# A graph network on one core: the run-in and the layer borders rearranged, GpSimd's last unit spread over the last stage

### What is the reference?

```python
h = jnp.maximum(_layernorm(x, axis=-1), 0.0)
# first network, for each of 3 layers l, with x starting as h
si = x @ attn_w[l, :d]
sj = x @ attn_w[l, d:]
scores = si[:, :, None] + sj[:, None, :] + attn_b[l]
scores = jnp.where(scores >= 0, scores, 0.2 * scores)
scores = jnp.where(mask, scores, -jnp.inf)        # mask: adjacency with the diagonal
attn = jax.nn.softmax(scores, axis=-1)
agg = jnp.einsum('bij,bjd->bid', attn, x)
h = layernorm(x + agg, g1[l], beta1[l])
ff = jax.nn.gelu(h @ W1[l] + b1[l], approximate=False) @ W2[l] + b2[l]
x = layernorm(h + ff, g2[l], beta2[l])
# second network, on h = relu(layernorm(input + result))
Wh = jnp.einsum('bnf,fo->bno', h, W)
e = (Wh @ a1)[:, :, None] + (Wh @ a2)[:, None, :]
e = jnp.where(e > 0, e, ALPHA * e)
e = jnp.where(adj > 0, e, NEG_INF)
attention = jax.nn.softmax(e, axis=2)
kth = jax.lax.top_k(attention, 16)[0][:, :, -1:]
attention = jnp.where(attention < kth, 0.0, attention)
x = x + jax.nn.elu(jnp.einsum('bij,bjo->bio', attention, Wh))
```

### What was edited?

- Run-in: x of group 0 is loaded first; ScalarE instead of GpSimd makes the rounded copy of x for units 0 and 1; VectorE's order is rebuilt, with group 2's moments and mask after the first unit's transposed rows. TensorE transposes the identity into a free tile 45 and 12 times.
- The bias products of all three layers are done in the run-in, from copies of W1 that are loaded into unused slots of `state`, into a tile of their own.
- W2 of a layer is split inside the layer's first unit: ScalarE's part ahead of its fifth GELU, VectorE's between its sixth, seventh and eighth low parts. TensorE waits for all of it before the unit's first contraction.
- Last stage: the attention columns are made late in unit `UNITS - 2`, ScalarE normalises group 0 before the last unit's GELUs, and GpSimd enters the last stage's steps without doing the last unit's scaling, shift and addition first; these lie in steps 2, 3 and 4.

```diff
 
         block = ctx.enter_context(nc.Block())
 
-        def final_steps(eng, step):
-
-            step(0, 0)
-            step(1, 1)
-            with eng.Fori(0, GROUPS // 2 - 3) as i:
-                step(2 * i + 2, 0)
-                step(2 * i + 3, 1)
+        def final_steps(eng, step, peeled=2):
+
+            for k in range(peeled):
+                step(k, k % 2)
+            with eng.Fori(peeled // 2, GROUPS // 2 - 2) as i:
+                step(2 * i, 0)
+                step(2 * i + 1, 1)
             for k in range(GROUPS - 4, GROUPS):
                 step(k, k % 2)
 
...
@@ -334,23 +351,28 @@
                 sp.dma_start(vec[:, :, :, :].rearrange("p l v d -> p (l v d)")[:, at],
                              vectors[at].partition_broadcast(P)).then_inc(vec_loaded, DMA)
 
-            sp.dma_start(ident[:, :], diagonals[:, 0:P]).then_inc(const_loaded, DMA)
-            sp.dma_start(g_raw[:, 0, 0:P], diagonals[:, P:2 * P]).then_inc(const_loaded, DMA)
+            load_nodes(0)
+            sp.dma_start(ident[:, :], diagonals[:, 0:P]).then_inc(ident_loaded, DMA)
+            load_edges(0, adj_in_h_bias(0))
+            load_nodes(1)
+            load_vectors(0, 1)
+            sp.dma_start(ab_col[:, :], attn_b.partition_broadcast(P)).then_inc(const_loaded, DMA)
             sp.dma_start(b1_col[:, :], b1).then_inc(const_loaded, DMA)
-            sp.dma_start(ab_col[:, :], attn_b.partition_broadcast(P)).then_inc(const_loaded, DMA)
-            load_group(0, adj_in_h_bias(0))
-            load_vectors(0, 1)
-            load_group(1, adj_in_h_bias(1))
+            sp.dma_start(h[:, 0, 0:P], diagonals[:, P:2 * P]).then_inc(const_loaded, DMA)
             load_weights(0, 0)
             load_weights(0, 1)
-            sp.wait_ge(mask_made, 1)
-            load_group(2, adj_in_h_bias(2))
+            load_edges(1, adj_in_h_bias(1))
+            for l in range(1, LAYERS):
+                sp.dma_start(w1_copy(l), w1[l:l + 1, :, :].rearrange("l (k p) n -> p (l k) n", p=P)
+                             ).then_inc(w1_early[l - 1], DMA)
+            load_group(2, adj_in_state)
             store_mask(0)
             store_mask(1)
             load_weights(0, 2)
             load_weights(0, 3)
             load_vectors(1, LAYERS)
             sp.wait_ge(w_split, CHUNKS)
+            sp.wait_ge(bias_terms_done, LAYERS)
             load_group(3, adj_in_w_raw(3))
             load_group(4, adj_in_w_raw(4))
             store_mask(2)
...
@@ -524,15 +549,13 @@
                 feed_scale(l, t, relu_norm)
 
             relu_root(0)
-            attend(0, True)
             relu_root(1)
-            relu_root(2)
             pool.wait_ge(vec_loaded, DMA)
             fold_row_bias(0, 1)
             gather_scale(0, 0)
-            attend(1, True)
             pool.wait_ge(row_bias_set, 1)
             gather_bias(0, 0)
+            relu_root(2)
             pool.wait_ge(vec_loaded, 2 * DMA)
             fold_row_bias(1, LAYERS)
             last_shift = vec[:, LAYERS - 1, VEC.index("beta2"), :]
...
@@ -593,12 +616,21 @@
 
             def final_step(k, p):
 
+                at = k if isinstance(k, int) else None
                 wait_alone(pool, kept_done, k + 1)
-                if not (isinstance(k, int) and k == 0):
+                if at == 0:
+                    root(norm2_index(UNITS - 1))
+                if at == 2:
+                    scale_rows(last, UNITS - 1)
+                if at == 3:
+                    shift_rows(last, UNITS - 1)
+                if at == 4:
+                    add_input(GROUPS - 1)
+                if at != 0:
                     add_result(k - 1)
-                if not (isinstance(k, int) and k + 3 >= GROUPS):
+                if at is None or at + 3 < GROUPS:
                     final_mask(k + 3, 1 - p, 1 - p, (k + 3) // 2 + 2 if p else (k + 2) // 2)
-                if isinstance(k, int) and k == 1:
+                if at == 5:
                     relu_root(2 * GROUPS - 1)
 
             gather_scale(last, UNITS - 1)
...
@@ -608,14 +640,13 @@
             relu_root(2 * GROUPS - 4)
             final_mask(0, 0, 0, 1)
             scale_rows(last, UNITS - 2)
+            shift_rows(last, UNITS - 2)
             add_input(GROUPS - 2)
             final_mask(1, 1, 0, 2)
             relu_root(2 * GROUPS - 3)
             relu_root(2 * GROUPS - 2)
             final_mask(2, 0, 0, 3)
-            feed_scale(last, UNITS - 1)
-            add_input(GROUPS - 1)
-            final_steps(pool, final_step)
+            final_steps(pool, final_step, 6)
             add_result(GROUPS - 1)
 
 
...
@@ -637,11 +668,20 @@
             def enter(g):
                 relu_norm(g, lambda c: state_row(g, c), lambda c: state_row(g, c))
 
-            def edge_scores(u):
+            def attend(u):
+
+                act.wait_ge(relu_done, u + 1)
+                if u > 0:
+                    act.wait_ge(agg_done, u)
+                nc.scalar.activation(x_hi[:, :, :], state[:, u, :, :], ACT.Copy
+                                     ).then_inc(x_hi_done, 1)
+
+            def edge_scores(u, first=False):
+
                 act.wait_ge(scores_done, u + 1)
                 act.wait_ge(src_done, u + 1)
                 for b in (1, 0):
-                    if b == 0:
+                    if b == 0 and not first:
                         act.wait_ge(logits_done, GRAPHS * u + 1)
                     for c in range(b * NB, (b + 1) * NB):
                         ins = nc.scalar.activation(edges[:, c, :], s_ps[:, b * NB, :], ACT.Relu,
...
@@ -704,11 +744,15 @@
                 column = 0 if func is ACT.Exp else 1
                 nc.scalar.activation(table_out[:, column:column + 1], ident[:, 0:1], func)
 
-            def step(l, t, gathers=True, attends=True, w1_next=False, enters=False):
+            def step(l, t, gathers=True, attends=True, w1_next=False, enters=False, w2=False):
                 fetch_table(ACT.Gelu)
                 for f in range(FB):
                     if f == 4 and enters:
                         enter(t + 2)
+                    if f == 4 and w2:
+                        if not (isinstance(l, int) and l == 0):
+                            act.wait_ge(y_done, 2 * GROUPS * l)
+                        split_weights(l, W2_CHUNKS)
                     if f == 1 and gathers:
                         transposed_hi(t + 1)
...
@@ -725,32 +769,33 @@
                     exps(t + 2)
 
             enter(0)
+            attend(0)
+            enter(1)
             edge_scores(0)
-            enter(1)
+            split_weights(0, (0,))
             exps(0)
             transposed_hi(0)
-            split_weights(0, W1_CHUNKS)
+            split_weights(0, (1,))
+            attend(1)
+            edge_scores(1, first=True)
             norm1(0)
-            edge_scores(1)
+            h_hi(0)
             exps(1)
-            split_weights(0, W2_CHUNKS)
-            h_hi(0)
-            def last_step(l):
-                step(l, l * GROUPS + GROUPS - 1, w1_next=True)
-                act.wait_ge(y_done, 2 * GROUPS * (l + 1))
-                split_weights(l + 1, W2_CHUNKS)
-
-            with act.Fori(0, GROUPS - AHEAD) as t:
+
+            step(0, 0, enters=True, w2=True)
+            with act.Fori(1, GROUPS - AHEAD) as t:
                 step(0, t, enters=True)
             step(0, GROUPS - 3, enters=True)
             step(0, GROUPS - 2)
-            last_step(0)
+            step(0, GROUPS - 1, w1_next=True)
             with act.Fori(1, LAYERS - 1) as l:
...
@@ -820,9 +865,8 @@
             act.wait_ge(wo_loaded, 2 * DMA)
             act.wait_ge(agg_done, UNITS)
             nc.scalar.activation(wo_hi, wo_raw, ACT.Copy).then_inc(wo_hi_done, 1)
+            final_norm(0)
             for f in range(FB):
-                if f == 4:
-                    final_norm(0)
                 gelu(last, UNITS - 1, f)
...
@@ -909,26 +953,38 @@
                 if c % 2:
                     ins.then_inc(y_done, 1)
 
-            def bias_terms(l):
-
-                for i in range(2):
-                    pe.wait_ge(w_loaded[i], DMA * (2 * l + 1))
-                for f in range(FB):
+            def bias_terms(l, f0=0, f1=FB):
+
+                if l == 0:
+                    pe.wait_ge(const_loaded, 3 * DMA)
+                    for i in range(2):
+                        pe.wait_ge(w_loaded[i], DMA)
+                else:
+                    pe.wait_ge(w1_early[l - 1], DMA)
+                rows = w_raw if l == 0 else w1_copy(l)
+                for f in range(f0, f1):
+                    at = l * FB + f
                     for k in range(KB):
-                        ins = nc.tensor.matmul(z_ps[:, 0, f:f + 1], w_raw[:, k, f * P:(f + 1) * P],
+                        ins = nc.tensor.matmul(bias_ps[:, at:at + 1], rows[:, k, f * P:(f + 1) * P],
                                                beta1_col(l, k), start=(k == 0), stop=(k == KB - 1))
-                ins.then_inc(bias_terms_done, 1)
```

(196 more changed lines are left out.)

4 lines of the change are left out of this document (removed).

### What did one profiled run look like?

One profiled execution on the slowest core, in us unless ns is written; L12 is line 12 of the kernel. 1 busy time (PEld: TensorE's weight loads), 2 busy tenths in 40 slices (PEclk: granted clock), 3 DMA queues, 4 the chain that ended last, 5 costly groups with the idle time before them and its releaser, 6 DMA issues.

```text
span 1631.7 us, 35558 instructions
## 1 busy us (share of the span) xinstructions
PE 1565.8 (96%) x10752; PEld 1452.0 (89%) x10752; DVE 1359.3 (83%) x4011; ACT 1239.0 (76%) x2410; POOL 888.2 (54%) x728
## 2 busy tenths in 40 slices
PE   3699999999999999999999999999999999999995
PEld 3599999999999999999999999999999998989995
DVE  6699999999888787878787878888888886888884
ACT  2688888888877777777777777777777775689995
POOL 2355555656554545454554555666666666365553
PEclk9799999999999999999999999999999999999997
DMA  5210101010101000000000020010101011122221
GB/s 171 101 64 32 64 32 64 32 64 6 46 7 40 7 13 6 8 12 6 13 6 13 33 72 19 20 39 19 39 19 39 19 33 44 35 78 77 77 65 52
DMA packets 54507, 64.78 MB, mean 40 GB/s; under 512 B 2624, under 2 KB 47168, under 8 KB 54336
## 3 DMA queue, kind: packets, MB, share of 16 engines
q1 hardware_dynamic: 54464, 64.25, 12.1%
HBM read 51.66 MB, written 12.58 MB: 39 GB/s over the span
## 4 chain that ended last, share of the span: by engine, by line
PE 90%; DVE 5%; ACT 2%; issue 1%; POOL 1%; DMA 0%; POOLq 0%; SPq 0%; DVEq 0%; ACTq 0%
PE y_ps L844 12%; PE y_ps L846 12%; PE y_ps L845 12%; PE z_ps L844 11%; PE z_ps L845 11%; PE z_ps L846 11%; PE s_ps L844 4%; PE s_ps L846 4%; PE s_ps L845 4%; PE z_ps L888 3%; PE s_ps L867 3%; PE s_ps L856 1%; DVE w_lo L1254 1%; PE z_ps L867 1%; DVE pt_lo L1189 0%
## 5 line engine op out<-in xcount | busy, mean ns | idle before, releaser
L844 PE MATMUL y_ps<-w_hi,gt_hi 128*128 128x256 f32 x1536 | 440.0, 286 | 0.6 <-DVE gt_lo L1224 0.6
L845 PE MATMUL y_ps<-w_lo,gt_hi 128*128 128x256 f32 x1536 | 435.6, 284 | 0.0
L846 PE MATMUL y_ps<-w_hi,gt_lo 128*128 128x256 f32 x1536 | 435.6, 284 | 0.0
L687 ACT ACTIVATE z_ps<-z_ps,b_col 128x512 f32<-128x512 f32 x384 | 254.2, 662 | 156.8 <-PE z_ps L846 142.3
L844 PE MATMUL z_ps<-ht_hi,w_hi 128*128 128x512 f32 x768 | 304.8, 397 | 12.5 <-DVE ht_lo L1218 10.6
L1224 DVE TENSOR_TENSOR gt_lo<-z_ps,gt_hi 128x512 fp32r<-128x512 f32 x384 | 262.3, 683 | 55.0 <-ACT gt_hi L690 54.2
L845 PE MATMUL z_ps<-ht_lo,w_hi 128*128 128x512 f32 x768 | 300.7, 391 | 0.0
L846 PE MATMUL z_ps<-ht_hi,w_lo 128*128 128x512 f32 x768 | 299.7, 390 | 0.0
L844 PEld LDWEIGHTS y_ps<-w_hi,gt_hi 128*128 128x128 f32 x1536 | 295.4, 192 | 3.1 <-DVE gt_lo L1224 1.2
L845 PEld LDWEIGHTS y_ps<-w_lo,gt_hi 128*128 128x128 f32 x1536 | 295.7, 193 | 1.9
L846 PEld LDWEIGHTS y_ps<-w_hi,gt_lo 128*128 128x128 f32 x1536 | 295.5, 192 | 0.0
(11 more groups left out here) (150 smaller groups left out, 3695.1 us busy)
## 6 DMA issues: line engine op xcount, KB each, us to landing
h_bias<-in_adj SPq DMA_DIRECT2D x19, 512.0 KB, 4.4
state<-in_x SPq DMA_DIRECT2D x16, 512.0 KB, 3.6
mask<-mask_store SPq DMA_DIRECT2D x32, 256.0 KB, 2.8
w_raw<-in_x SPq DMA_DIRECT2D x16, 512.0 KB, 3.5
out_x<-state SPq DMA_DIRECT2D x16, 512.0 KB, 3.1
w_raw<-in_adj SPq DMA_DIRECT2D x13, 512.0 KB, 4.5
w_raw<-in_w SPq DMA_DIRECT2D x12, 512.0 KB, 4.3
mask_store<-mask SPq DMA_DIRECT2D x16, 256.0 KB, 4.3
```

The source lines that it names most:

```text
L687: nc.scalar.activation(z_ps[:, f % RING, :], z_ps[:, f % RING, :], ACT.Gelu, bias=b1_col[:, bass.ds(l * FB + f, 1)]).then_inc(g_done, 1)
L844: nc.tensor.matmul(out_ap, l_hi, r_hi, start=(first and n == 0), stop=False)
L845: nc.tensor.matmul(out_ap, l_hi, r_lo, start=False, stop=False)
L846: ins = nc.tensor.matmul(out_ap, l_lo, r_hi, start=False, stop=(last and n == len(pairs) - 1))
```

### What were the times without the change?

| what | before |
|---|---|
| median of 3 runs | 1637.31 us (1636.22 to 1639.19) |
| profiled execution: own time, span | 1633.52 us, 1631.7 us |
| TensorE busy, share of the span | 1565.8 us, 96% |
| VectorE, ScalarE, GpSimd busy | 1359.3, 1239.0, 888.2 us |
| mean granted TensorE clock | 0.984 |
| TensorE in the chain that ended last | 90% |
| a unit in the middle of layer 0 (84.80 to 112.30 us) | 27.50 us, TensorE busy 27.50 us |
| DMA moved, mean rate | 64.78 MB, 40 GB/s |

### Did it help?

The kernel now needs 1.1% less time.

The changed kernel takes 1619.7 us (median of 4, 1618.96 to 1622.11) against 1638.25 us for the kernel before (median of 4): a ratio of 0.9891, with a 95% interval of 0.9874 to 0.9908. That is 18.5 us less. The two profiled executions are 14.6 us apart (spans 1631.7 and 1617.1 us), as that of before was a short one (1633.52 us against timed runs of 1636.22 to 1639.2).

The account below looks back on a forecast made before the run. TensorE was taken to bound the kernel's middle, so gains lay where it waits: run-in 13, borders 4, attention columns 2.5 and GpSimd's mask 4.5 us, 24 us off 1637.3, giving 1613 us, range 1604 to 1626.

Parts of the forecast that it names:

- the run-in: Before the feed-forward's first product: that product comes 17 us earlier, the first unit pays back about 4, net 13 us.
- the borders: Two layer borders: 3.47 us of bias products and 0.46 us idle each; net 2 us each, 4 together.
- the last stage: Entry to the last stage: attention columns about 2.5 us and GpSimd's mask about 4.5 us, 7 us less.
- GpSimd's mask: Entry to the last stage: the mask comes a step earlier; 4.1 us idle and a 0.94 clock, about 4.5 us.
- The attention columns: Before the last unit: 5.77 us of attention columns leave the chain, worth about 2.5 us.
- The first unit then paid back: First unit: splitting W2 beside the third group's entry delays ScalarE and VectorE, costing about 4 us.
- the path of 40 us: Run-in: x near 5, relu 11, exponentials 18, aggregation 27, first norm 35, split 40; first product near 40 us.
- 1.7 us of stall: At each border: contraction waits for the whole W2, split late in the unit, about 1.7 us.
- The way to a slower kernel: Three first units: W2's split starves TensorE some 10 us each, run-in start held at 50 us; near 1645 us, slower 0.03.

### Why was the prediction right in its time and wrong in its parts?

The forecast was 1613 us in a range of 1604 to 1626; 1619.7 us were measured. Its sum of 24 us was 13 for the run-in, 4 for the borders and 7 for the last stage. The sum came near by luck: one term was far too large and two were too small.

The main cause of the measured outcome is the entry to the last stage: with that part of the change alone the kernel took 1627.51 us against 1638.77 us, 11.3 of the 18.5 us. The mechanism was foreseen and undersized. GpSimd's mask was forecast at 4.5 us and brought 5.3 alone (1633.49 us): by removing a wait of 3.5 us, and a stretch behind it in which seven products took 0.43 instead of 0.23 us. The attention columns, with the earlier normalisation, were put at 2.5 us; by the difference of the two runs they are worth 6.0, by the traces 5.0: the stretch from the unit before the last to its transposed norm, in which the columns lay, shrank by 3.93 us (22.99 to 19.06), and the one behind it, in which the normalisation lay, by 1.1 (no run parts these two). The columns' 5.77 us of VectorE work showed as one TensorE wait of 1.8 us, but products behind the pause also ran at the lower level (0.21 instead of 0.12 us), and I had left that out. I also took 5.77 us for the columns' own price. Two of the four products took 2.60 us in place of 0.42 beside GpSimd's scaling and shift (VectorE, then GpSimd, kernel before):

```profile
1343.85 2.60 DVE L1381 SCALAR_TENSOR_TENSOR g_raw<-vec 128x256 bf16<-128x256 f32 x1
...
1346.38 2.60 DVE L1381 SCALAR_TENSOR_TENSOR g_raw<-vec 128x256 bf16<-128x256 f32 x1
...
1343.52 2.65 POOL L512 TENSOR_TENSOR state<-state,vec 128x1024 f32 x1 [1.91 <-DVE state L1076]
1346.32 2.38 POOL L515 TENSOR_TENSOR state<-state,vec 128x1024 f32 x1 [0.15 <-POOL state L512]
```

In the changed kernel all four took 2.6 us together. The split of W2 ahead of the first expansion was stretched in the same way: its 5.18 us are two operations of 2.98 and 2.28 us beside work of GpSimd, and the same form takes 1.2 us elsewhere in that profile.

The run-in was the step that failed. I said the first product would start near 40 us, 17 us earlier, from traced durations placed along the new path. It started at 51.16, 6.1 us earlier. The first unit then paid back 4.1 us, as forecast (4): TensorE waits 3.2 us there for W2. So 2.0 us were left, not 13. Of the 11.2 us by which the path was too short, 4.8 were there when the exponentials were ready (22.8 us, not 18), 3.1 came in TensorE's queue, 0.4 from there to the end of the aggregation (35.3 us, not 27) and 2.8 behind it. What the path of 40 us missed:

- VectorE's first row product waits for a 64 KB constant that is queued behind the vectors: it started at 13.70 us instead of the 11 assumed. The vectors that it reads landed near 12.1 us (7.4 after their issue at 4.70), the constant at 13.54, so the constant is some 1.4 us of this. In the changed kernel with the last stage put back the same load landed 1.4 us later still, and the first expansion started at 53.48 us.
- TensorE's program put the layer's 32 bias products (6.6 us) and the 12 fills (2.7) ahead of the transposed probabilities, which started at 25.9 us although the exponentials were ready at 22.8. All of it ran at half clock. I took the 45 fill transposes as a warm engine. They did raise it (22 took 0.20 us each up to 9.00 us, the rest 0.11), but a pause of 4.0 us followed, and the granted clock was 0.50 from 15.74 to 35.2 us. With full transposes in place of most of the products, which leaves out most of the beta1 part of the bias, the first expansion came at 44.75 us and the kernel took 1614.25 us. That run takes products away and raises the clock at once; at the lower clock, with only the 12 fills and most products of layers 1 and 2 left out, the expansion came at 46.55 us, so 4.6 of these 6.4 us came without a higher clock.
- GpSimd's four small operations for the first norm took from 39.27 to 43.30 us, against 40.37 to 42.52 before, because VectorE's split of W1 now runs beside them. The timeline after, GpSimd and then VectorE:

```profile
39.27 1.10 POOL L463 TENSOR_SCALAR var_eps<-mean_var 128x4 f32<-128x4 f32 x1 [24.22 <-DVE mean_var L1128]
40.52 1.85 POOL L466 TENSOR_TENSOR rstd<-var_eps,minus_half 128x4 f32<-128x4 f32 x1
...
39.02 2.45 DVE L1312 SCALAR_TENSOR_TENSOR w_lo<-w_raw,b_col,w_hi 128x1024 fp32r<-128x1024 f32 x2
```

The same two took 0.23 and 1.04 us before. The Trainium skill (SBUF — State Buffer, Who interferes with whom) says that a VectorE instruction with two SBUF inputs contends with a GpSimd instruction that reads SBUF, and that the later one blocks until the earlier is done. This trace agrees as far as it goes: the first GpSimd operation starts inside the first split and ends near the middle of the pair's 2.45 us, the second ends 0.9 us after the pair.

- The bias products of layers 1 and 2 lie in the chain with 11.7 us (8.46 and 3.21), but most of that stood beside the wait for the first norm: with 56 of these 64 and the 12 fills left out, the expansion came 4.6 us earlier.

The borders were forecast at 2 us each and brought 1.2 us for both in the profiles, and 5.8 where the old border loses its clock. I took 3.47 us of products and 0.46 of idle time from one trace and did not see that the clock may fall to half while the products run; in two other profiles with the same border that made it 7.4 us per border, against 4.33 where the clock stayed at 1.00. What the change gives back was undersized as well: 1.7 us of stall were forecast for the split of W2, and 2.9 and 3.0 were measured. Behind the second of these waits the granted clock was 0.66 for 5 us, and that border lost 5.42 us where the first lost 3.56.

The way to a slower kernel that I named, some 10 us of starving in three first units, was three times too large: 3.2, 2.9 and 3.0 us.

### What carries over to other kernels?

Place the same instruction in two traces and tabulate the lead: that shows at once which part of a compound change pays, and here it was not the part with the longest diff. A path rebuilt from traced durations has to carry the queue in front of each operation and the clock at which its duration was taken. A long operation is first compared with the same form elsewhere, since what ran beside it may have stretched it, and work that was moved beside another engine's chain has to be checked for what it slows there. One profile may be a lucky one: where its time lies below the timed runs, read the suspected stretch in a second execution before taking its price.

### What did the runs show of the hardware?

One-column products (a full weight load each) took 0.108 us each at full clock in the profile of before and 0.21 at the lower level, and the level fell while TensorE ran nothing else and was never idle: in one profile from 1.00 to 0.58 about 2 us after they began, with no pause ahead of them, while in the profile of before the same 32 left it at 1.00. Full 128-column float32 transposes of the identity kept it at 1.00 in the one run that put them there (45 in 5.11 us). The Trainium skill (TensorE: Matmul & The Clock Gate, What's actually happening) says that the throttled state is the default and that activity releases it; that alone does not tell why the level fell here without idle time, and no run settles it.

The recorded clock is not always the engine's: in the profile of before, 16.67 to 23.60 us are marked 1.00, yet 32 one-column products took 6.96 us, 0.217 us each, as at the lower level:

```profile
16.67 6.96 PE L918 MATMUL z_ps<-b_col,w_raw 128*128 128x1 f32 x32
```

Later, at 33.9 us, the aggregation's products went from 0.21 to 0.12 us apart with no change in the record. The duration of one form is the safer sign.
